# Order of VectorE work where the convolution ends: four channel-pair adds ahead of the low parts of the first two weight chunks

**Profiler page.** The page is one execution under the profiler, slowest core; times in us unless marked ns, Lnnn a source line. Parts: engine busy times, 40 slices in busy tenths (PEclk is TensorE's granted clock), DMA queues, the critical chain, the costliest instruction groups (busy, mean ns, idle before and its releaser), DMA issues.

```text
span 2142.0 us, 34284 instructions
## 1 busy us (share of the span) xinstructions
PE 2077.5 (97%) x10432; PEld 1767.6 (83%) x10432; DVE 1606.0 (75%) x2134; ACT 968.3 (45%) x1269; POOL 112.0 (5%) x197
## 2 busy tenths in 40 slices
PE   2998999999999999999999999999999999999998
PEld 2998888878888788888888888888888888888887
DVE  7795999999999978878786347358878788853433
ACT  2222888888887434343333225334333343333232
POOL 3100000000001223200000000000000000000000
PEclk9999999999999999999999999999999999999999
DMA  4998999989998666634334976444433334255554
GB/s 167 339 340 331 352 358 350 361 337 354 355 353 288 180 172 194 201 107 110 93 103 132 281 219 216 176 123 117 103 97 104 104 98 110 69 162 180 195 179 134
DMA packets 260518, 441.53 MB, mean 206 GB/s; under 512 B 147638, under 2 KB 151926, under 8 KB 240758
## 3 DMA queue, kind: packets, MB, share of 16 engines
q1 hardware_dynamic: 246934, 410.79, 58.1%
q0 software_dynamic: 11360, 29.92, 4.6%
q10 hardware_dynamic: 2176, 0.26, 0.1%
HBM read 400.74 MB, written 63.73 MB: 217 GB/s over the span
## 4 chain that ended last, share of the span: by engine, by line
PE 90%; DVE 7%; issue 1%; DMA 1%; ACT 1%; DVEq 0%; SPq 0%; ACTq 0%
PE ps L2051 20%; PE ps L2052 20%; PE ps L2053 20%; PE ps L1973 6%; PE ps L1975 6%; PE ps L1974 6%; PE ps L1945 4%; PE ps L2130 2%; PE ps L2129 2%; PE ps L1982 2%; PE ps L2166 1%; PE ps L2167 1%; DMA W<-in_w 1%; DVE wdl L1509 0%; DVE rows L1509 0%
## 5 line engine op out<-in xcount | busy, mean ns | idle before, releaser
L2051 PE MATMUL ps<-rows,oph 128*128 128x512 f32 x1196 | 467.3, 391 | 1.1 <-DVE opl L1509 0.6
L2052 PE MATMUL ps<-rows,oph 128*128 128x512 f32 x1196 | 466.9, 390 | 0.0
L2053 PE MATMUL ps<-rows,opl 128*128 128x512 f32 x1196 | 465.4, 389 | 0.0
L1416 DVE TENSOR_TENSOR part<-W,part 128x2048 fp32r<-128x2048 f32 x152 | 342.9, 2284 | 13.4 <-ACT part L802 12.5
L802 ACT ACTIVATE part<-W 128x2048 fp32r<-128x2048 f32 x152 | 290.5, 1915 | 83.3 <-DMA W<-in_w 78.7
L1512 DVE TENSOR_TENSOR tmp<-ps,tmp 128x512 f32<-128x512 f32 (+1 forms) x340 | 233.6, 688 | 112.7 <-PE ps L2130 62.1
L1509 DVE TENSOR_TENSOR wdl<-wraw,wdh 128x1024 fp32r<-128x1024 f32 x92 | 112.7, 1224 | 259.6 <-ACT wdh L867 259.6
L2051 PE MATMUL ps<-acb_h,wdh 128*128 128x512 f32 (+1 forms) x736 | 280.6, 381 | 2.5 <-DVE acb_l L1509 2.5
L2052 PE MATMUL ps<-acb_l,wdh 128*128 128x512 f32 (+1 forms) x736 | 279.7, 380 | 0.0
L2053 PE MATMUL ps<-acb_h,wdl 128*128 128x512 f32 (+1 forms) x736 | 279.6, 380 | 0.0
L2053 PEld LDWEIGHTS ps<-rows,opl 128*128 128x128 f32 x1196 | 224.6, 188 | 47.5
(11 more groups left out here) (227 smaller groups left out, 2835.0 us busy)
## 6 DMA issues: line engine op xcount, KB each, us to landing
W<-in_w SPq DMA_DIRECT2D x152, 1024.0 KB, 6.7
raw<-in_wgu SPq DMA_DIRECT2D x168, 256.0 KB, 2.8
wraw<-in_wd SPq DMA_DIRECT2D x84, 512.0 KB
toep<-kpad SPq DMA_DIRECT2D x32, 1024.0 KB, 9.2
lraw<-picked_b SPq DMA_DIRECT2D x88, 256.0 KB, 4.0
raw<-kept_acts SPq DMA_DIRECT2D x88, 256.0 KB, 3.5
kept_acts<-tmp SPq DMA_DIRECT2D x84, 256.0 KB, 2.3
rraw<-kept_rows SPq DMA_DIRECT2D x36, 256.0 KB, 5.7
```

Source lines behind the costliest of these rows:

```text
L1416: V.tensor_tensor(out=wl[c][:], in0=W[:, c], in1=wh[c][:].bitcast(F32), op=ALU.subtract).then_inc(w_lo, 1)
L2051: mm(to, lhsT=wh, rhs=mh, start=start, stop=False)
L2052: mm(to, lhsT=wh, rhs=ml, start=False, stop=False)
L2053: return mm(to, lhsT=wl, rhs=mh, start=False, stop=stop)
```

**Starting point.**

- median of 3 runs: 2148.53 us (2146.87 to 2148.54)
- profiled execution, its own time: 2143.76 us
- its span in the trace: 2142.0 us, mean granted clock 0.998
- TensorE matmuls busy: 2077.5 us, 97% of the span
- VectorE busy: 1606.0 us, 75%
- ScalarE busy: 968.3 us, 45%
- chain that ended last: PE 90%, DVE 7%, issue 1%, DMA 1%, ACT 1%

**Reference program.**

```python
x = x + _L0_cond_ref(x, ...)                 # causal convolution by FFT, plus x*D, masked by length
x = x + jnp.einsum('bsi,boi->bso', x, L1_weight[itok_B_0_15])   # 16 weights of 1024 x 1024
x = x + jnp.einsum('bij,bkj->bik', x, L2_weight[itok_B_1_14])
x = x + _L3_cond_ref(x, ...)                 # gated MLP, F = 2752, with low-rank additions
```

**Change tried.** VectorE adds all four pairs of the last group, raises `step_added`, and only then makes the low parts of chunks 0 and 1. Chunks 2 and 3 and the rows' low parts keep their order behind them. No instruction is added or removed, and no other engine's program changes.

```diff
-            add_conv(NCHUNK - 1, 0)
-            add_conv(NCHUNK - 1, 1)
-            cut_chunk(0, 0)
-            add_conv(NCHUNK - 1, 2)
-            cut_chunk(0, 1)
             count = dve.value_load(counts[0:1, 0:1], min_val=B // 2, max_val=STEPS)
             both = places(0, 0)
-            add_conv(NCHUNK - 1, 3)
+            for i in range(PAIRS):
+                add_conv(NCHUNK - 1, i)


             dve.wait_ge(x1_done, H // TG)
             V.memset(tick[:, 3:4], 0.0).then_inc(step_added, 2)
+            cut_chunk(0, 0)
+            cut_chunk(0, 1)
```

**Predicted.** The prediction took TensorE to set the pace of both picked layers once the rows are released. An earlier start of 4.2 us less 0.4 us of new waits gave 3.8 us, hence 2144.7 us, range 2143.0 to 2147.6.

**After the run.** New time over old: 0.9979, so close to no change.

| | before | after |
|---|---|---|
| median, 12 runs each on one chip | 2148.53 us (2143.56 to 2151.42) | 2143.32 us (2141.75 to 2146.52) |
| ratio | | 0.9979, 95% interval 0.9970 to 0.9988 |
| profiled execution, its own time | 2143.76 us | 2145.35 us |
| its span | 2142.0 us | 2143.7 us |

By the ratio the changed kernel is faster by 0.21%, which is 4.5 us (2.6 to 6.4); the two medians differ by 5.2 us. The two profiled executions stand the other way round: that of before is near the fastest of its kernel, that of after near the slowest. So their spans can't be compared; they have to be read stage by stage.

What follows compares the result with a forecast made beforehand.

Steps and rivals of the forecast that it cites:

- First picked matmul 4.2 us earlier: At the convolution's end: first picked matmul near 202.3 us instead of 206.47, 4.2 us earlier.
- The signal: VectorE's release of the rows: near 201.2 us instead of 205.41, once pair 3 is added right after its matmuls.
- Why it was late before: Rows wait for the signal at 205.41 us, which VectorE raises only after a 2.27 us weight cut and pair 3.
- The clock, and VectorE as the cap: First eight matmuls: 3.75 us at low clock; a higher clock's gain is capped by VectorE's cut of chunk 2 at 209.6.
- What the weight loads give back: First steps: reloads of chunks 0 and 1 start some 3 and 2 us later; up to 1 us of waits, likeliest 0.4.
- Nothing later should take it back: After the first steps: the remaining 3.8 us gain stays, since TensorE bounds the rest.
- The rival forecast: Later reloads, almost full VectorE: TensorE waits 0.25 us in some 37 steps, 9 us, about 2153.5 us; slower's chance 0.06.

Runs made afterwards that it cites:

- a second comparison: Changed kernel run again unchanged, against the kernel before: 2143.25 us, ratio 0.9983 (0.9974 to 0.9992).
- a second pair of traces: Both kernels run again unchanged, each for a second trace: kernel before 2147.47 us (ratio 1.0008), changed kernel 2143.25 us (ratio 0.9983).

**Why the prediction was right, and where a term of it was too small.**

**The cause.** The kernel is faster because TensorE no longer waits for two weight cuts when the convolution ends. With the signal that releases the rows put behind those cuts again, and all else as in the changed kernel, it took 2146.74 us beside 2146.64 before (ratio 0.9998, 0.9989 to 1.0007); with the signal ahead of them 2143.32 beside 2148.53 (0.9979) and, in a second comparison, 2143.25 beside 2146.64 (0.9983). The new order of the adds and the later release of the weight loads, which that kernel kept, together bring nothing.

**First picked matmul 4.2 us earlier: right.** The idle time before it fell from 7.20 to 2.98 us. In a second pair of traces it fell from 6.06 to 2.97 us. The signal was forecast 1.9 us behind the convolution's end and stood 1.92 us behind it.

**Why it was late before: only half said.** The prediction laid TensorE's wait to the one cut of 2.27 us and the add right ahead of the signal. In the chain of waits of the kernel before, the longest piece of this stretch is a load, that of chunk 0:

```profile
185.63 9.96 DMA W<-in_w
195.62 1.92 ACT part L802
197.56 2.29 DVE part L1416
202.63 0.92 issue
204.26 1.03 DVE X L1286
206.47 3.75 PE ps L1999 x8
```

The first of the two cuts, that of chunk 0, stood between pairs 1 and 2, so pair 2, the cut of chunk 1, pair 3 and the signal all waited behind a landing. In the three traces with the old order (one of them with lighter loads from the second step on), chunk 0's high part began at 194.53, 195.62 and 195.99 us and the signal came at 204.33, 205.41 and 205.79: 9.79 to 9.80 us later each time, while the convolution ended at 199.33, 199.27 and 199.18. In three traces with the new order the signal came 1.90 to 1.92 us after the convolution's end, wherever that lay (199.81, 202.42 and 200.97 us). The change took the load off TensorE's path. The Trainium skill, "PSUM — Partial Sum Buffer", section "Engine vs sequencer instructions", says that VectorE's queue is strictly first in, first out; the traces agree: pair 2 was masked at 199.77 us in the kernel before, behind the cut, and at 195.25 us in the changed one.

**The clock, and VectorE as the cap: right in sum, not in detail.** The eight first matmuls took 3.75 us before, at the lower of the two levels (granted clock 0.50 from 205 to 209 us). The forecast kept them there, chunk 2 then starting at 209.8 us, 10.5 us behind the convolution's end, held by VectorE's cuts. The changed kernel came to nearly that start by two other ways. In its first trace the eight took 2.56 us: behind a wait of 2.98 us they began at the high level, the clock fell in 204 to 205 us (granted 0.60), stood at 0.50 from 205 to 207 and was back at 1.00 at 208. TensorE then ran without a pause up to chunk 2, which began at 210.10 us, 10.3 us behind the convolution's end; VectorE had that chunk's low part ready about 0.3 us earlier and did not hold it. In its second trace the eight took 2.09 us and the clock stayed at 1.00, but TensorE ran into VectorE, which was busy end to end with cuts:

```profile
209.56 1.21 PE L2004 MATMUL ps<-part,rl 128*128 128x512 f32 x4 [1.17 <-DVE rl L1441]
```

It waited 1.17 us for the low part of the rows, and chunk 2 began 10.1 us behind the convolution's end. So the cap by VectorE that the forecast named held where the clock stayed high. Up to the first transposes the gain is 22.91 - 18.50 = 4.4 us, and 4.3 in the second pair of traces. In the first pair 4.2 us of it lie in the idle time and 0.2 behind it (15.71 us from the first matmul to the first transposes, then 15.52). In the second pair it is 3.1 and 1.2 (16.59, then 15.42), since the second trace of before stayed at the low clock up to 211 us. So the forecast 4.2 us met its size, but that the idle time gave all of it is luck of the one trace it was read from: where chunk 0 landed 1.09 us sooner, the idle time gave 3.1.

**What the weight loads give back: right cause, too small, wrong place.** The forecast counted 0.4 us of new waits, in the first steps, because reloads start later while TensorE wants them sooner. Measured were 0.8 to 1.0 us over 17 steps: 201.19 and 201.09 us, beside 200.15 and 200.31 before. The first step lost nothing (transposes at 218.31 and 230.09 us, the usual 11.78 apart); the loss came in single steps later, 0.15, 0.48 and 0.31 us in the first trace and 0.67, 0.21 and 0.08 in the second. The term was too small: the later start was put at some 3 us for chunk 0, but the rows of the kernel before give 3.7 (its cut ended at 199.85 us, the forecast one at 203.6), and the traces show the first reload at 200.06 us before and 204.24 after, 3.6 us later when measured from the convolution's end. That the load traffic does it is shown: with every load after the first step cut to three quarters, the changed kernel ran the same 17 steps in 200.15 us, with VectorE and ScalarE as busy. The chain of waits in the two costliest steps goes through a load of 8.02 us (0.48 us lost) and one of 7.76 us (0.67 us lost); from 240 to 400 us the median load took 7.1 us from issue to landing in both traces of the changed kernel, 5.8 and 6.0 in those of before. That TensorE's lead has used up the slack that hid such landings fits this, but no run here measured the slack.

At full size the transfers moved 355 GB/s in this stretch at 94% busy in one trace of the changed kernel and 358 at 97% in the other. The Trainium skill, "HBM Reference", section "Specifications (TRN2)", gives about 358 GB/s as a core's share with both cores of a pair streaming and some 425 GB/s for a core alone. The mean here lies at the first figure, but TensorE's pace sets it: 4 MB (4.19 million bytes) for each step of 11.77 us is 356 GB/s, the kernel before moved 356 and 355 at 92% busy, and with three quarters of the load it was 269. Single microseconds went higher (418 from 207 to 208 us in the changed kernel), and no run here shows where the ceiling lies.

**"Nothing later should take it back": not shown either way.** The part across the change of layers took 26.00 and 29.02 us in two traces of the kernel before, 28.88 and 25.94 in two of the changed one. It took 28.0 us with the signal put back behind the cuts and 26.4 us with only the second cut moved. In the three long cases, of 28 to 29 us, TensorE waited 2.0 to 2.9 us in all for product copies (1.6 us in those of 25.9 and 26.0 us) and its clock dropped behind it; the case of 26.4 us has a wait of 2.0 us and no drop. The second transposes of the layer's last step, and 432 to 436 us (columns: TensorE, its weight loads, VectorE, ScalarE, GpSimd, granted clock, transfers' share, GB/s), in the first trace of before:

```profile
433.61 0.66 PE L1982 MATMUL ps<-ident,prod 128*128 128x128 f32 x4 [1.61 <-ACT prod L808]
...
432.00:436.00 4.00, 2.08 (x10) 1.63 (x11) 2.34 (x6) 3.65 (x7) 0.00 (x0) 1.00 0.97 360
```

and in the first trace of after:

```profile
432.26 0.66 PE L1980 MATMUL ps<-ident,prod 128*128 128x128 f32 x4 [2.42 <-ACT prod L808]
...
432.00:436.00 4.00, 3.44 (x11) 2.63 (x12) 3.04 (x4) 3.99 (x5) 0.00 (x0) 0.61 0.92 367
```

In the first two traces that one place, 2.9 us, and a convolution that ended 0.5 us later hid the gain of 3.4 us. With lighter loads both orders took 25.9 to 26.0 us there and waited 1.59 us. Long cases came with the old order and with the new one; two traces of each kernel are too few to say whether the change makes them more frequent, or whether lighter loads prevent them.

**The sum.** Forecast were 4.2 - 0.4 = 3.8 us and 2144.7 us. The traces give 4.4 - 0.9 = 3.5 us, the ratios of two comparisons 4.5 us (2.6 to 6.4) and 3.6 us (1.7 to 5.6), and the medians were 2143.32 and 2143.25 us. The rival forecast, a wait of 0.25 us in each of 37 steps and a slower kernel, did not come: most steps kept their 11.77 us.

**What to carry to other kernels.**

Where an engine with an in-order queue does two kinds of work at a hand-over, put first what releases the engine that stands still, and look for a load's landing anywhere ahead of the release: here a cut of 2.29 us there also brought a landing into TensorE's path. Moving only part of such work may bring nearly nothing: with only the later of the two cuts moved, the first transposes came 0.5 to 0.7 us sooner, with both 4.4. When a change is worth 0.2%, measure stages from a common event in several traces: here the ends of two spans had the wrong sign.

**What was not expected of the hardware.**

- Reading three registers on VectorE between two adds left it idle for 1.16 us, in the kernel with only the second cut moved. In the kernel before the same reads ran beside a cut and cost nothing. In the changed kernel these reads stand ahead of the adds and cost nothing, since VectorE waits there anyway (some 2.8 us for TensorE before each pair).
- Behind 2.97 to 2.98 us of idle time TensorE's next eight matmuls still began at the high clock in three traces (2.09, 2.56 and 2.84 us for eight, the clock falling during the eight in the latter two), behind 6.06 to 7.67 us at the low one in five (3.75 us).
- An earlier start within a stretch at the low clock is worth little. In two traces of the kernel before, chunk 0 landed 1.09 us earlier in one than in the other. There the first matmul came 7.20 - 6.06 = 1.14 us sooner behind the convolution's end, but the first transposes only 0.26 us sooner, since the low clock lasted on: the groups of four behind it took 1.91 and 1.48 us instead of 1.43 and 1.08.
